# A block of attention and experts on eight cores: biases added at the reading of the products instead of by products of their own, and the second norm's chain rearranged over three engines

## The chip, the cores and the metric

The kernel runs as one program on the 8 cores of one Trainium2 chip. Each core takes 256 of the 2048 tokens and reads the 256 tokens ahead of them (the halo) again, so that no core waits for another. The metric is the device time in microseconds of the slowest core, as a median of several executions.

## What is computed

The reference, cut to what matters (2048 tokens, 128 channels, 16 heads of 8 channels, 8 experts of which each token uses 2):

```python
xn = layernorm(x)
# attention branch
h = ln1(xn)
q, k, v = split(h @ qkv_w + qkv_b)
scores[delta] = q . shift(k, delta) * scale + pos_bias   # delta: 0..32, 48, 64, 96, 128, 192
out = softmax(scores) applied to shift(v, delta)
x1 = xn + (out * sigmoid(h @ gate_w + gate_b)) @ out_w + out_b
attn = x1 + gelu(ln2(x1) @ fc1_w + fc1_b) @ fc2_w + fc2_b
# expert branch
w = top 2 of softmax(xn @ router_w.T + router_b)
ffn = sum over e of w[e] * (act(xn @ gate_up[e] + bias[e]) @ down[e] + down_bias[e])
y = x + attn + ffn
```

## The kernel before

Each core holds four tiles of 128 tokens: 0 and 1 are the halo, 2 and 3 its own. Every engine has its own hand-written list of instructions in the program's order, and semaphores tie the lists together; nothing is reordered by a tool. TensorE's order is the list at the end of its block: keys and values of the tiles (`keys_values`, L792), router logits (L822), near scores (L813), gate and token-wise q (`gate_and_q`, L799 to L803), values by head (L830), then the experts' first products (L847) mixed with the near values (`near_values`, L888) and the maxima (`maxima_to_tokens`, L875).

Attention has two parts. The near one (shifts 0 to 32) works with blocks of 32 queries and windows of 64 keys: TensorE adds the scores onto a band of position biases that ScalarE copied into PSUM (`band_out`, L363; for the first core's first block VectorE adds a mask at L557), VectorE takes maxima (L563), subtracts (L568) and transposes (L574) after ScalarE's exponent (L419). The far one (shifts 48, 64, 96, 128, 192) needs k and v shifted along the tokens, which lie on the partitions. So `far_evac` (L397, ScalarE) copies k and v of two tiles from PSUM to `kvf`, twice; SyncE waits for both (L207) and starts six transfers from `kvf` to `kvf` (L212, L214). They stand in SyncE's queue behind all the loads of weights, of which the two of `fc_sb` (L203, L204) are the last. When all six have landed, GpSimd forms q times k for the two own tiles (`far_scores`, L305), VectorE sums (`far_score_sum`, L633), and the chain goes over nfar (L639), nall (L644, which waits for L875's result), the exponent (L462), the sums of values (L651 to L681), the transposes (L926) and the last expert's first products (L847) to attn_ps (L934) and x1 (L707).

The biases of k, v and of q by token: k and v are left with no bias on v (it is added later, L699), and the bias of k and q comes from a product of its own (`add_row`, L747), whose weights are 40 rows of ones and whose other side is `bias_row`: row 0 holds the biases as rounded by ScalarE (L382), row 32 the rest, from GpSimd (L261). The first `keys_values` waits for that row (`bias_done`). `add_row` runs in front of each of the two `keys_values` and of the q products in `gate_and_q`.

The end: after x1 come the second norm's statistics (L711, L714), ScalarE's root (L471), VectorE's reciprocal (L719) and the normed tiles z2 (L723), two transposes (L943), the scaled h2_t (tile 0 by VectorE, L727; tile 1 by ScalarE, L475), the first feed-forward products (L951), GELU (L479) and the second (L960). In between, VectorE clips the experts' up halves (`clip`, L579) and multiplies them with their gates (`times_gate`, L589), GpSimd multiplies with the routing weights (`times_weight`, L323), and TensorE adds each expert's output (`experts_out`, L860). The last addition waits for all eight of these (L734). Semaphores that the change touches: `qtok_done` (q_tok ready), `rs2_done` (L719), `z2_done`, `z2_tr` (transposes), `h2_a`, `h2_b`, `far_ev`.

`zeros(n, b)` (L752) issues n products of zeros, 128x512 in bf16, into bank b; nothing reads what they write.

## Time and profile before

| | us |
|---|---|
| median of 3 runs | 48.41 (48.32 to 48.75) |
| profiled execution, its own time | 48.99 |
| span of its slowest core, core 0 | 47.1 |
| time around the span | 1.9 |
| spans of all cores | 47.1, 45.3, 44.8, 46.2, 44.9, 46.2, 46.3, 45.9 |

The span runs from a core's first instruction to its last. Starts are microseconds from the span's start. In a chain of waits, each row is what the row below it waited for. PE is TensorE, DVE VectorE, ACT ScalarE, POOL GpSimd, SP SyncE; a q behind a name is its queue. Two instructions of a row marked x2 are pipelined, so that its time is less than the sum of both. A float32 product of TensorE shows as two matmuls.

### The profile page before, as it was taken

To read this page: it belongs to the slowest core of one execution; us is meant where nothing else is said; L and a number is where in the kernel's file an instruction comes from. 1 tells how busy PE (TensorE), PEld (TensorE's weight loads), DVE (VectorE), ACT (ScalarE), POOL (GpSimd) and SP (SyncE) were. 2 spreads that over 40 slices of the span, in tenths; PEclk is the share of its full clock that TensorE was granted. 3 is DMA by queue.
4 is the path that set the end of the run, shared out by engine and by line. 5 is a ranking of instruction groups with operands and counts; after the bars stand their busy time and mean duration, and the time that the engine had idled before them with its cause. 6 is when DMAs were issued, how large, how long until landed. Compare 5 with 4: busy or idle time off the path is not lost.

```text
span 47.1 us, 1045 instructions; the slowest of 8 cores (44.8 to 47.1 us)
## 1 busy us (share of the span) xinstructions
PE 39.8 (85%) x363; PEld 28.4 (60%) x363; DVE 32.0 (68%) x91; ACT 28.9 (61%) x62; POOL 26.1 (55%) x47
## 2 busy tenths in 40 slices
PE   0999895729999999996899999999999837999900
PEld 0333144319788859692898798678792404889800
DVE  2005974994440499899899789999999999603220
ACT  0560409999907945939962569997798395392000
POOL 1990009289738980309998839980969755340000
PEclk9999999999755899999999999999999999999999
DMA  0399499979995098910000299500000000000011
GB/s 0 50 301 115 121 260 189 153 184 414 406 377 195 12 210 245 270 46 14 0 7 7 70 275 327 230 10 0 0 0 0 7 0 0 0 0 14 0 56 56
DMA packets 3654, 5.44 MB, mean 115 GB/s; under 512 B 560, under 2 KB 2752, under 8 KB 3648
## 3 DMA queue, kind: packets, MB, share of 16 engines
q1 hardware_dynamic: 3184, 5.02, 39.6%
q10 hardware_dynamic: 432, 0.34, 2.5%
q8 instruction: 3, 0.05, 0.4%
q14 instruction: 3, 0.02, 0.2%
q0 software_dynamic: 32, 0.00, 0.0%
HBM read 4.31 MB, written 0.14 MB: 94 GB/s over the span
## 4 chain that ended last, share of the span: by engine, by line
PE 58%; DMA 12%; DVE 9%; ACT 7%; issue 4%; POOL 2%; SPq 1%; ACTq 0%
PE ps L847 14%; DMA wa<-in_w_first 12%; PE ps L813 9%; PE ps L888 8%; PE ps L792 7%; PE ps L951 4%; PE ps L960 4%; ACT vbd L438 3%; DVE th L589 3%; PE ps L860 3%; DVE z L723 2%; PE ps L747 2%; PE ps L830 2%; POOL bias_row L261 2%; PE ps L803 1%
## 5 line engine op out<-in xcount | busy, mean ns | idle before, releaser
L323 POOL TENSOR_TENSOR act_w<-th,w_rep 128x256 f32<-128x256 f32 x8 | 6.2, 786 | 3.7 <-DVE th L589 3.7
L847 PE MATMUL ps<-xn_t,gu 128*128 128x256 f32 x32 | 8.1, 392 | 0.0
L847 PEld LDWEIGHTS ps<-xn_t,gu 128*128 128x128 f32 x32 | 5.7, 189 | 1.0 <-ACT up L430 0.3
L752 PE MATMUL ps<-warm 128*128 128x512 bf16 x12 | 5.0, 587 | 1.2 <-DVE warm L497 1.2
L430 ACT ACTIVATE up<-ps,up_bias 128x256 f32<-128x256 f32 x8 | 3.8, 479 | 2.1 <-PE ps L847 2.1
L860 PE MATMUL ps<-act_w,down_sb 128*128 128x256 f32 x16 | 4.7, 399 | 0.3 <-POOL act_w L323 0.2
L813 PE MATMUL ps<-kbd,qm 128*128 128x256 f32 x16 | 4.6, 436 | 0.0
L563 DVE TENSOR_REDUCE nmax<-ps 128x8 f32<-128x512 f32 x4 | 2.7, 682 | 2.7 <-PE ps L813 2.6
L888 PE MATMUL ps<-vbd,prob_t 128*32 128x36 f32 x128 | 3.9, 199 | 0.5 <-ACT vbd L438 0.5
L589 DVE SCALAR_TENSOR_TENSOR th<-th,up 128x256 f32<-128x256 f32 x8 | 4.1, 546 | 0.1
L888 PEld LDWEIGHTS ps<-vbd,prob_t 128*32 128x32 f32 x128 | 3.7, 112 | 0.8 <-ACT vbd L438 0.8
L813 PEld LDWEIGHTS ps<-kbd,qm 128*128 128x128 f32 x16 | 3.7, 236 | 0.7
L305 POOL TENSOR_TENSOR prod<-q_tok,kvf 128x640 f32<-128x640 f32 x2 | 3.1, 1546 | 1.2 <-DMA kvf<-kvf 1.2
L860 PEld LDWEIGHTS ps<-act_w,down_sb 128*128 128x128 f32 x16 | 2.7, 189 | 1.7 <-POOL act_w L323 1.5
L424 ACT ACTIVATE th<-ps,wa 128x256 f32<-128x256 f32 x8 | 3.6, 477 | 0.0
L752 PEld LDWEIGHTS ps<-warm 128*128 128x128 bf16 x12 | 1.5, 134 | 3.5 <-issue 1.7
L792 PE MATMUL ps<-wa,h_t 128*128 128x256 f32 x8 | 3.2, 540 | 0.0
L419 ACT ACTIVATE prob<-prob 128x512 f32<-128x512 f32 x4 | 2.4, 626 | 1.2 <-DVE prob L568 1.1
L574 DVE STREAM_TRANSPOSE prob_t<-prob 128x512 f32<-128x512 f32 x4 | 2.8, 702 | 0.2 <-ACT prob L419 0.2
L568 DVE TENSOR_TENSOR prob<-ps,nmax 128x512 f32<-128x512 f32 x4 | 2.7, 677 | 0.0
L509 DVE BATCH_NORM_STATS2 stats<-xo 128x6 f32<-128x128 f32 x2 | 0.5, 284 | 2.9 <-DMA xo<-in_x_own 2.9
L338 POOL TENSOR_SCALAR up<-up 128x256 f32<-128x256 f32 x2 | 2.1, 1066 | 0.4 <-ACT up L430 0.4
(143 smaller groups left out, 84.5 us busy)
## 6 DMA issues: line engine op xcount, KB each, us to landing
gu<-in_gate_up SPq DMA_DIRECT2D x2, 512.0 KB, 8.9
w_rep<-w_rows SPq DMA_DIRECT2D x2, 512.0 KB, 5.1
kvf<-kvf SPq DMA_DIRECT2D x3, 192.0 KB, 3.0
down_sb<-in_down SPq DMA_DIRECT2D x1, 512.0 KB, 10.0
fc_sb<-in_fc SPq DMA_DIRECT2D x2, 256.0 KB, 7.2
wa<-in_w_first SPq DMA_DIRECT2D x1, 211.0 KB, 5.8
cl<-in_late_consts SPq DMA_DIRECT2D x1, 196.0 KB, 5.7
xo<-in_x_own SPq DMA_DIRECT2D x1, 192.0 KB, 3.3
```

The source lines that it names most:

```text
L305: P.tensor_tensor(heads_prod[:, t], q_tok[:, t, :].rearrange("p (h d) -> p h d", d=HD).unsqueeze(1).to_broadcast([128, NFAR, HEADS, HD]), ...
L323: P.tensor_tensor(act_w[:, e, :], th[:, e, :], w_rep[:, e, :], ALU.mult).then_inc(S["act_done"], 1)
L424: A.activation(th[:, e, :], bank(B_GU[e % len(B_GU)], 0, OWN), ACT.Gelu_apprx_sigmoid, bias=col(C_GU + 2 * e)).then_inc(S["th_done"], 1)
L430: A.activation(up[:, e, :], bank(B_GU[e % len(B_GU)], OWN, 2 * OWN), ACT.Identity, bias=up_bias[:, e:e + 1]).then_inc(S["u_done"], 1)
L574: V.transpose(prob_t[:, SC_BLOCKS * b:SC_BLOCKS * b + SC_BLOCKS].rearrange("p s g w -> p (s g w)"), prob[:, b, :]).then_inc(S["probt_done" ...
L589: V.scalar_tensor_tensor(out=th[:, e, :], in0=th[:, e, :], scalar=TOP, in1=up[:, e, :], op0=ALU.min, op1=ALU.mult).then_inc(S["gu_act"], 1)
L752: last = E.matmul(bank(b), warm[:, 0:128], warm[:], start=True, stop=True, skip_group_check=True)
L792: last = E.matmul(bank(B_FAR[p], 2 * D * i, 2 * D * i + 2 * D), h_t[:, 128 * k:128 * k + 128], wa[:, D:3 * D], start=False, stop=True, ski ...
L813: last = E.matmul(sc[b][:, i].rearrange("p g w -> p (g w)"), qm[:, s].rearrange("p j r -> p (j r)"), kbd[:, :, BLOCK * s:BLOCK * s + WINDO ...
L847: last = E.matmul(bank(B_GU[e % len(B_GU)], OWN * half, OWN * half + OWN), gu[:, e, INNER * half:INNER * half + INNER], xn_t[:], start=Tru ...
L860: return E.matmul(bank(B_ACC, 0, OWN), down_sb[:, e, :], act_w[:, e, :], start=False, stop=(e == EXPERTS - 1), skip_group_check=True)
L888: last = E.matmul(O_NEAR[32 * g:32 * g + 32, t, VB * hg:VB * hg + VB], prob_t[:, s, hg, BLOCK * half:BLOCK * half + BLOCK], vbd[:, s + hal ...
```

## The change

- No `add_row`. The biases of q and k, repeated over 128 partitions, come with the gate's weights (`w_gate` is 192 KB instead of 64 KB); the v half of `kv_row` is zeros. `far_evac` is now VectorE's, a tensor_tensor that adds the row while it reads PSUM, ahead of the router's work on VectorE. For q, ScalarE still scales and copies (`q_copied`), and GpSimd adds the scaled row (`qtok_done`).
- The band of the first bank comes in full for each core (`first_consts` is 256 KB instead of 144 KB), so that VectorE's mask (L557) goes.
- TensorE: both `keys_values` stand ahead of the logits; `maxima_to_tokens` stands behind the last `near_values`; `near_values` now alternates between two blocks in its innermost loop.
- GpSimd: `nmax_m` stands between the two `far_scores`; after the fifth `times_weight` it norms tile 1 of z2, which was VectorE's.
- VectorE: `times_gate(5)` takes the place of `clip(6)`, which comes after z2.
- TensorE's end: three products of zeros ahead of the z2 transposes and two behind them; `experts_out(5)` goes from behind the transposes to behind the fc1 products.

The diff, cut to its core (semaphore names and most unchanged lines are left out):

```diff
+        q_row_s = sb("q_row_s", [128, D])
-        wg = sb("wg", [128, D])
+        wgr = sb("wgr", [128, 4 * D])
+        wg, q_row, kv_row = wgr[:, 0:D], wgr[:, D:2 * D], wgr[:, 2 * D:4 * D]
...
-                sp.dma_start(wg[:], w_gate).then_inc(S["wg_in"], 16)
+                sp.dma_start(wgr[:, 0:3 * D], w_gate).then_inc(S["wg_in"], 16)
...
-                pool.dma_start(row_raw[:], row).then_inc(S["row_in"], 16)
-                P.memset(bias_row[:].bitcast(fp32), 0.0).then_inc(S["bias_zero"], 1)
-                P.memset(ones[:].bitcast(fp32), 1.0)
+                P.memset(wgr[:, 3 * D:], 0.0).then_inc(S["row_zero"], 1)
...
-                pool.wait_ge(S["row_hi"], 1)
-                pool.wait_ge(S["bias_zero"], 1)
-                P.tensor_tensor(bias_row[32:33, :], row_raw[:], bias_row[0:1, :].bitcast(fp32), ALU.subtract
-                                ).then_inc(S["bias_done"], 1)
-                pool.wait_ge(S["bias_done"], 1)
-                pool.wait_ge(S["bias_done"], 1)
+                pool.wait_ge(S["wg_in"], 16)
+                link(P.tensor_scalar(q_row_s[:], q_row, SCALE, None, ALU.mult))
...
                 pool.wait_ge(S["gate_tanh"], 1)
                 P.tensor_scalar(gate_t[:], gate_t[:], 0.5, 0.5, ALU.mult, ALU.add).then_inc(S["gate_done"], 1)
-                for t in range(OWN_TILES):
-                    far_scores(t)
+                pool.wait_ge(S["q_copied"], 1)
+                P.tensor_tensor(q_tok[:], q_tok[:], q_row_s[:].unsqueeze(1).to_broadcast([128, OWN_TILES, D]), ALU.add
+                                ).then_inc(S["qtok_done"], 1)
+                far_scores(0)
                 pool.wait_ge(S["near_max"], SC_BANKS)
                 P.tensor_tensor(nmax_m[:].rearrange("p s g j -> p (s g) j"),
                                 nmax[:].rearrange("p s g -> p (s g)").unsqueeze(2).to_broadcast([128, BLOCKS * HG, J]),
                                 cb[:, C_JM:C_JM + J].unsqueeze(1).to_broadcast([128, BLOCKS * HG, J]), ALU.mult
                                 ).then_inc(S["nmask_done"], 1)
+                far_scores(1)
...
-                for e in range(EXPERTS):
+                for e in range(5):
+                    times_weight(e)
+                pool.wait_ge(S["stats2"], 1)
+                pool.wait_ge(S["rs2_done"], 1)
+                P.tensor_scalar(z2[:, 1, :], x1[:, 1, :], mv[:, 1, 0:1], rs[:, 0, 1:2], ALU.subtract, ALU.mult
+                                ).then_inc(S["z2_pool"], 1)
+                for e in range(5, EXPERTS):
...
-                    A.copy(sc[b].rearrange("p s g w -> p s (g w)"), ca[:, A_BAND:A_BAND + HG * WINDOW].unsqueeze(
-                        1).to_broadcast([128, SC_BLOCKS, HG * WINDOW])).then_inc(S["band_done"], 1)
+                    band = ca[:, A_BAND:A_BAND + HG * WINDOW].unsqueeze(1).to_broadcast([128, SC_BLOCKS, HG * WINDOW])
+                    if b == 0:
+                        band = ca[:].rearrange("p (s n) -> p s n", s=SC_BLOCKS)
+                    A.copy(sc[b].rearrange("p s g w -> p s (g w)"), band).then_inc(S["band_done"], 1)
...
-                act.wait_ge(S["bias_zero"], 1)
-                act.wait_ge(S["row_in"], 16)
-                A.copy(bias_row[0:1, :], row_raw[:]).then_inc(S["row_hi"], 1)
-                def far_evac(p):
-                    act.wait_ge(S["far_ps"], p + 1)
-                    A.copy(kvf[:, 8 * p:8 * p + 5:4].rearrange("p s k n -> p s (k n)"),
-                           bank(B_FAR[p]).rearrange("p (s n) -> p s n", s=2)).then_inc(S["far_ev"], 1)
-                far_evac(0)
-                far_evac(1)
-                          ).then_inc(S["qtok_done"], 1)
+                          ).then_inc(S["q_copied"], 1)
...
-                dve.wait_ge(S["ca_in"], 16)
-                dve.wait_ge(S["band_done"], 1)
-                V.tensor_tensor(sc[0][:, 0, :, 0:BLOCK], sc[0][:, 0, :, 0:BLOCK],
-                                ca[:, A_START:A_START + BLOCK].unsqueeze(1).to_broadcast([128, HG, BLOCK]), ALU.add
-                                ).then_inc(S["start_done"], 1)
+                def far_evac(p):
+                    dve.wait_ge(S["far_ps"], p + 1)
+                    V.tensor_tensor(kvf[:, 8 * p:8 * p + 5:4].rearrange("p s k n -> p s (k n)"),
+                                    bank(B_FAR[p]).rearrange("p (s n) -> p s n", s=2),
+                                    kv_row.unsqueeze(1).to_broadcast([128, 2, 2 * D]), ALU.add).then_inc(S["far_ev"], 1)
+
+                dve.wait_ge(S["wg_in"], 16)
+                dve.wait_ge(S["row_zero"], 1)
+                far_evac(0)
+                far_evac(1)
...
                 clip(5)
-                clip(6)
+                times_gate(5)
                 dve.wait_ge(S["sd2_done"], 1)
                 V.reciprocal(rs[:, 0, 0:OWN_TILES], sd[:, 0, 0:OWN_TILES]).then_inc(S["rs2_done"], 1)
-                times_gate(5)
                 dve.wait_ge(S["rs2_done"], 1)
-                for t in range(OWN_TILES):
-                    V.tensor_scalar(z2[:, t, :], x1[:, t, :], mv[:, t, 0:1], rs[:, 0, t:t + 1], ALU.subtract, ALU.mult
-                                    ).then_inc(S["z2_done"], 1)
+                V.tensor_scalar(z2[:, 0, :], x1[:, 0, :], mv[:, 0, 0:1], rs[:, 0, 0:1], ALU.subtract, ALU.mult
+                                ).then_inc(S["z2_done"], 1)
+                clip(6)
                 times_gate(6)
...
-                def add_row(out_ap, c0):
-                    E.matmul(out_ap, ones[0:40, :], bias_row[0:40, c0:c0 + D].unsqueeze(1).to_broadcast([40, 2, D]),
-                             start=True, stop=False, skip_group_check=True)
-                    add_row(bank(B_FAR[p]).rearrange("p (i n) -> p i n", i=2)[:, :, 0:D], D)
-                                        wa[:, D:3 * D], start=False, stop=True, skip_group_check=True)
+                                        wa[:, D:3 * D], start=(i == 0), stop=True, skip_group_check=True)
...
-                    add_row(bank(B_GATE, OWN, 2 * OWN).rearrange("p (t n) -> p t n", t=OWN_TILES), 0)
+                    E.matmul(bank(B_GATE, 0, OWN), wg, h_t[:, HALO:], start=True, stop=True)
-                        last = E.matmul(out_ap, h_t[:, HALO + 128 * t:HALO + 128 * t + 128], wq, start=False, stop=True,
-                                        skip_group_check=True)
+                        last = E.matmul(out_ap, h_t[:, HALO + 128 * t:HALO + 128 * t + 128], wq, start=True, stop=True)
...
-                    if b == 0:
-                        pe.wait_ge(S["start_done"], 1)
-                        pe.wait_ge(S["qtok_done"], 1)
+                        pe.wait_ge(S["q_copied"], 1)
...
-                    for s in range(SC_BLOCKS * b, SC_BLOCKS * b + SC_BLOCKS):
-                        g, t = s % 4, s // 4
-                        for hg in range(HG):
-                            for half in range(2):
+                    for hg in range(HG):
+                        for half in range(2):
+                            for s in range(SC_BLOCKS * b, SC_BLOCKS * b + SC_BLOCKS):
+                                g, t = s % 4, s // 4
...
-                pe.wait_ge(S["bias_done"], 1)
                 keys_values(0)
+                keys_values(1)
                 logits()
-                keys_values(1)
                 pe.wait_ge(S["kbd_dve"], 2)
...
                 experts_in(1)
                 experts_in(2)
-                maxima_to_tokens()
                 near_values(2)
                 near_values(3)
+                maxima_to_tokens()
                 experts_in(3)
...
                     experts_out(e)
-                pe.wait_ge(S["z2_done"], OWN_TILES)
-                for t in range(OWN_TILES):
+                pe.wait_ge(S["u_done"], EXPERTS)
+                pe.wait_ge(S["th_done"], EXPERTS)
+                zeros(3, 1)
+                for t, name in enumerate(("z2_done", "z2_pool")):
+                    pe.wait_ge(S[name], 1)
                     E.transpose(bank(B_Z2[t], 0, 128), z2[:, t, :], ident).then_inc(S["z2_tr"], 1)
-                experts_out(5)
+                zeros(2, 0)
                 pe.wait_ge(S["h2_a"], 1)
                 pe.wait_ge(S["h2_b"], 1)
                 pe.wait_ge(S["fc1_in"], 16)
-                pe.wait_ge(S["u_done"], EXPERTS)
-                pe.wait_ge(S["th_done"], EXPERTS)
                 for f in range(FC):
                     E.matmul(bank(B_FC1[f], 0, OWN), fc1_sb[:, 128 * f:128 * f + 128], h2_t[:],
                              start=True, stop=True).then_inc(S["fc1_ps"], 1)
-                for e in range(6, EXPERTS):
+                for e in range(5, EXPERTS):
                     last = experts_out(e)
...
-        start = np.full((128, BLOCK), 0.0 if core else CLOSED, f32)
-        return np.concatenate([band.reshape(128, -1), start], axis=1)
+        first = band.copy()
+        if core == 0:
+            first[:, :, 0:BLOCK] = CLOSED
+        return np.concatenate([first.reshape(128, -1), band.reshape(128, -1)], axis=1)
-        "w_first": np.concatenate([qkv_w, per_channel, headmask, jmask], axis=1), "w_gate": a["L0_attn_gate_w"],
-        "row": qkv_b[None, 0:2 * D], "router": a["L0_ffn_router_weight"].T,
+        "w_first": np.concatenate([qkv_w, per_channel, headmask, jmask], axis=1), "w_gate": np.concatenate([a["L0_attn_gate_w"], rows(qkv_b[0:D]), rows(qkv_b[D:2 * D])], axis=1),
+        "router": a["L0_ffn_router_weight"].T,
```

TensorE before, from the fifth expert's output to the end (xo is the identity, z the normed z2, fc_sb the two feed-forward weights):

```order
L860 MATMUL ps<-act_w,down_sb 128x256 x5
L943 MATMUL ps<-xo,z 128x128 x2
L860 MATMUL ps<-act_w,down_sb 128x256
L951 MATMUL ps<-h_t,fc_sb 128x256 x4
L860 MATMUL ps<-act_w,down_sb 128x256 x2
L960 MATMUL ps<-hid,fc_sb 128x128 x8
```

and after the change:

```order
L847 MATMUL ps<-act_w,down_sb 128x256 x5
L744 MATMUL ps<-warm 128x512 x3
L932 MATMUL ps<-xo,z 128x128 x2
L744 MATMUL ps<-warm 128x512 x2
L938 MATMUL ps<-h_t,fc_sb 128x256 x4
L847 MATMUL ps<-act_w,down_sb 128x256 x3
L947 MATMUL ps<-hid,fc_sb 128x128 x8
```

The sixth output has left its place behind the transposes, and zeros (warm) stand on both sides of these.

VectorE before, behind the second norm's statistics (mv), up to the scaled half tile h_t (here h2_t):

```order
L714 BN_AGGR mv<-stats 128x2 x2
L579 TENSOR_SCALAR up<-up 128x256 x2
L719 RECIPROCAL rs<-sd 128x2
L589 SCALAR_TENSOR_TENSOR th<-th,up 128x256
L723 TENSOR_SCALAR z<-x,mv,rs 128x128 x2
L589 SCALAR_TENSOR_TENSOR th<-th,up 128x256
L727 TENSOR_SCALAR h_t<-ps,wa 128x128
L579 TENSOR_SCALAR up<-up 128x256
```

and after:

```order
L711 BN_AGGR mv<-stats 128x2 x2
L576 TENSOR_SCALAR up<-up 128x256
L586 SCALAR_TENSOR_TENSOR th<-th,up 128x256
L716 RECIPROCAL rs<-sd 128x2
L718 TENSOR_SCALAR z<-x,mv,rs 128x128
L576 TENSOR_SCALAR up<-up 128x256
L586 SCALAR_TENSOR_TENSOR th<-th,up 128x256
L723 TENSOR_SCALAR h_t<-ps,wa 128x128
L576 TENSOR_SCALAR up<-up 128x256
```

One clip has moved from ahead of the reciprocal rs to behind z, and one of the two z is gone.

GpSimd before, from the far products (prod) to the routing products (act_w):

```order
L305 TENSOR_TENSOR prod<-q_tok,kvf 128x80x8 x2
L331 TENSOR_TENSOR nmax_m<-nmax,wa 128x128
L338 TENSOR_SCALAR up<-up 128x256 x2
L311 TENSOR_TENSOR prod<-expo,kvf 128x80x8
L315 TENSOR_TENSOR prod<-prod 128x32x8
L316 TENSOR_TENSOR prod<-prod 128x16x8
L317 TENSOR_TENSOR ofar<-prod 128x128
L323 TENSOR_TENSOR act_w<-th,w_rep 128x256 x8
```

and after:

```order
L319 TENSOR_TENSOR q_tok<-q_tok,q_row_s 128x256
L296 TENSOR_TENSOR prod<-q_tok,kvf 128x80x8
L324 TENSOR_TENSOR nmax_m<-nmax,wa 128x128
L296 TENSOR_TENSOR prod<-q_tok,kvf 128x80x8
L332 TENSOR_SCALAR up<-up 128x256 x2
L302 TENSOR_TENSOR prod<-expo,kvf 128x80x8
L306 TENSOR_TENSOR prod<-prod 128x32x8
L307 TENSOR_TENSOR prod<-prod 128x16x8
L308 TENSOR_TENSOR ofar<-prod 128x128
L314 TENSOR_TENSOR act_w<-th,w_rep 128x256 x5
L340 TENSOR_SCALAR z<-x,mv,rs 128x128
L314 TENSOR_TENSOR act_w<-th,w_rep 128x256 x3
```

There is one more addition (q_tok) ahead of the far products, nmax_m parts them, and a z stands among the act_w.

## Rows read from the trace of the kernel before

**Rows 1.** Spans and mean granted clock of the cores.

```profile
core 0: 47.1 us, clock 0.964
core 1: 45.3 us, clock 1.000
...
core 5: 46.2 us, clock 1.000
```

**Rows 2.** Busy time by stretch, core 0; last columns PEclk, DMA share, GB/s.

```profile
7.00:10.00 3.00, 1.59 (x9) 0.99 (x9) 2.20 (x5) 2.94 (x6) 1.89 (x5) 1.00 1.04 166
...
12.00:14.00 2.00, 2.00 (x6) 1.60 (x6) 1.09 (x6) 0.98 (x3) 0.93 (x6) 0.58 1.04 390
```

**Rows 3.** Chain that ended last, core 0: start, us, what.

```profile
9.51 0.72 POOL bias_row L261
...
10.28 0.38 PE ps L747
...
12.38 2.00 PE ps L792 x4
```

**Rows 4.** Chain that ended last, core 5, same columns.

```profile
12.87 0.59 ACT kvf L397
...
16.90 3.76 DMA kvf<-kvf
...
23.95 0.48 issue
...
38.63 0.43 PE ps L860 x2
...
41.19 0.86 PE ps L860 x4
```

**Rows 5.** Chain that ended last, core 1, same columns.

```profile
16.71 3.11 DMA kvf<-kvf
```

**Rows 6.** Busy time by stretch, core 5; columns as in rows 2.

```profile
8.00:9.00 1.00, 0.82 (x4) 0.42 (x4) 0.72 (x3) 0.99 (x4) 0.10 (x1) 1.00 1.01 147
...
14.00:15.00 1.00, 1.00 (x6) 0.62 (x4) 0.90 (x3) 1.00 (x4) 0.76 (x4) 1.00 0.70 244
...
18.00:19.00 1.00, 1.00 (x51) 0.91 (x41) 1.00 (x3) 0.45 (x2) 0.00 (x0) 1.00 1.12 235
```

**Rows 7.** Timeline, core 5, 36 to 42 us: start, us, engine, line.

```profile
36.26 0.57 DVE L579 TENSOR_SCALAR up<-up 128x256 f32<-128x256 f32 x2
...
36.59 1.28 ACT L473 ACT_TABLE_LOAD   x1
...
37.14 1.00 DVE L723 TENSOR_SCALAR z<-x,mv,rs 128x128 f32<-128x128 f32 x2
37.30 0.76 POOL L323 TENSOR_TENSOR act_w<-th,w_rep 128x256 f32<-128x256 f32 x1 [0.82 <-DVE th L589]
...
38.56 0.41 DVE L727 TENSOR_SCALAR h_t<-ps,wa 128x128 f32<-128x128 f32 x1
38.67 0.46 ACT L475 ACTIVATE h_t<-ps,wa 128x128 f32<-128x128 f32 x1 [0.58 <-PE ps L943]
...
39.23 1.97 PE L951 MATMUL ps<-h_t,fc_sb 128*128 128x256 f32 x8 [0.16 <-issue]
```

**Rows 8.** Four lines of core 5: duration ns min/median/max.

```profile
L723 DVE TENSOR_SCALAR z<-x,mv,rs x2: 334/538/741, 37.1 to 37.4; 128x128 f32<-128x128 f32 x2
...
L589 DVE SCALAR_TENSOR_TENSOR th<-th,up x8: 397/417/944, 31.6 to 39.5; 128x256 f32<-128x256 f32 x8
...
L255 POOL TENSOR_SCALAR xn<-xo,rs,xn_shift x2: 453/454/454, 7.0 to 7.4; 128x128 f32<-128x128 f32 x2
...
L568 DVE TENSOR_TENSOR prob<-ps,nmax x4: 646/680/692, 15.2 to 20.2; 128x512 f32<-128x512 f32 x4
```

**Rows 9.** Timeline, core 5, two earlier places, columns as in rows 7.

```profile
6.13 0.59 PE L752 MATMUL ps<-warm 128*128 128x512 bf16 x2
...
23.85 0.41 POOL L331 TENSOR_TENSOR nmax_m<-nmax,wa 128x128 f32<-128x128 f32 x1
```

22 lines of the change are left out of this document (8 added, 14 removed).

## The prediction

> **What bounds the kernel now.** I read the cores' spans first, then the stretches of busy time with the granted clock, then the chain of waits of two cores, then the transfers. The profiled execution took 48.99 us; the slowest core spans 47.1, which leaves 1.9 around it. The median of the runs shown, 48.41, is 0.6 lower.
>
> Two things make a core late. Core 0 has a mean clock of 0.964 and core 5 of 1.000, yet core 5 is only 0.9 us shorter (47.1 against 46.2) [rows 1]. On core 0 TensorE worked 1.59 of 3 us between 7 and 10, while it waited for the bias row, and from 12 to 14 its clock is 0.58, so mostly at the lower of its two levels, 1.2 GHz; its four products of the second key and value pair then take 2.00 us [rows 2, 3].
>
> Core 5 never slows. Its chain goes from ScalarE's second copy of k and v (it ends at 12.87 + 0.59 = 13.46) over SyncE's six issues to a transfer that lands at 16.90 + 3.76 = 20.66 [rows 4]. On core 1 the same landing is at 16.71 + 3.11 = 19.82 [rows 5]. Take the landing from the span: 46.2 - 20.7 = 25.5 on core 5, 45.3 - 19.8 = 25.5 on core 1. So on an undisturbed core the end is the landing of the shifted keys plus 25.5 us, whatever TensorE does before it. The question of this change is therefore what it does to that landing, and to the 25.5 us behind it.
>
> What sets the landing? Core 5's DMA engines are at a share of 1.01 from 8 to 9, 0.70 from 14 to 15 and 1.12 from 18 to 19 [rows 6]. The shifts stand behind all weights in one queue, and apart from a hole of 0.3 us the engines have work until shortly before the landing. I read that as: the queue's bytes decide, and the time of the first issue hardly does.
>
> **The front.** The row's own work goes: 0.72 us of GpSimd and products of 0.38 us in front of both pairs [rows 3], 0.72 + 2 x 0.38 = 1.5 us that TensorE gains by the second pair; the logits stand behind it too. VectorE now reads the pairs out. Its nearest row, 512 columns from PSUM with a second operand, takes 0.68 us against 0.59 for ScalarE's copy [rows 8, 4]; two of them hold the router's work by 1.4 us, which was ahead of TensorE and GpSimd by the same 1.5. So the near part and the issue of the shifts come about 1.5 us earlier, TensorE's list too. None of that passes the landing, by the reading above: gain 0 at the end, and TensorE will instead stand idle before the last near values, whose transpose waits on VectorE behind the first far sum. If the landing does follow the issue, the 1.5 us come through whole; this is a rival below.
>
> **The bytes.** The gate's transfer grows by 128 KB, the band's by 112, the row's 1 KB goes: 239 KB. At 390 GB/s, the rate of 12 to 14 on core 0 [rows 2], that is 0.61 us. If the hole of 0.3 us is filled, 0.3 remain; on an engine without a hole all 0.61. I take 0.45. The ends: none of it (a transfer nobody waits for), and 239 KB at the 147 GB/s of 8 to 9 [rows 6], 1.6 us. The band's bytes share the engines with the first weights, which only core 0 waits for.
>
> **The far scores.** The landing starts GpSimd's two products; nmax_m now stands between them. It takes 0.41 us [rows 9], so the second product is that much later. But VectorE's second sum did not start until 0.48 us of unexplained idle were over [rows 4], roughly while nmax_m ran. If that idle goes, the sum starts +0.0 later; if it stays, +0.4. I take 0.1. The added q_tok addition on GpSimd (two tiles at 0.45 by the nearest row [rows 8], 0.9 us) lies in its wait for the landing, and costs all 0.9 only if the landing came that much earlier. The maxima behind the last near values cost nothing as long as TensorE has finished them before nfar, which the second far sum still precedes.
>
> **The second norm.** Before: clips 5 and 6 (0.57 for both), reciprocal, gate 5, both z tiles from 37.14, 1.00 us [rows 7]. The two tiles took 334 and 741 ns [rows 8]: the second ran against GpSimd's act_w, 37.30 to 38.06 [rows 7]. Then gate 6, h2_t on VectorE 38.56 to 38.97, on ScalarE 38.67 to 39.13, and the feed-forward products start at 39.23 [rows 7].
>
> After: tile 0 still starts at about 37.1, since the gate stays ahead of it and is 0.1 us longer than the clip that left. Two courses:
> - Nobody blocks. z ends at 37.5, GpSimd's tile at 37.7, clip 0.28 and gate 0.41 end at 38.2, h2_t at 38.6. ScalarE cannot start before its table is in, at 36.59 + 1.28 = 37.87, plus 0.2 for its dummy; it ends at 38.5. The products start at 38.6, 0.6 earlier.
> - They block as in the 741 ns. z to 37.5, GpSimd's tile 0.45 behind it to 37.9, clip to 38.2, act_w 0.76 to 38.9, gate 0.41 to 39.3, h2_t to 39.7: 0.5 later. The change takes the clip into the path and pushes act_w into the gate.
>
> I take +0.15, nearer to the blocked course, because the rows show blocked instructions of 741 and 944 ns [rows 8].
>
> The Trainium skill (SBUF — State Buffer, "Who interferes with whom") says that a two-port tensor_scalar of VectorE, or one with two SBUF inputs, and a GpSimd instruction that reads SBUF shut each other out for a whole instruction, while reads of PSUM do not. By it the second course holds and the sum would be 0.35 us higher; it speaks against handing a tile to GpSimd here, because the two tiles then can't run side by side. By this rule, the 334 and 741 ns agree.
>
> **The last outputs.** Output 5 stood in the wait ahead of the products, 0.43 us, with 0.16 of idle left behind it [rows 4]. Now three outputs stand between the two feed-forward layers instead of two, which took 0.86 [rows 4], so 0.43 each: +0.43 at the end, since GELU works close behind each product (an activation of 128 columns takes 0.46 [rows 7]) and is done while the outputs run: TensorE alone is late. The five zero products take 0.3 us each at most (0.59 for two [rows 9]). Three lie behind the fifth output, in the wait for z that follows it, two more in the wait for h2_t: 0, and up to 0.3 if the tiles come early. Sum of the end: 0.15 + 0.43 = 0.58, from -0.2 to +1.0.
>
> **The sum.** Core 5: 46.2 + 0.45 + 0.10 + 0.58 = 47.3, plus 1.9 around it 49.2. Core 0's detour by the lower clock should be gone, as TensorE no longer waits for the row, so such a core falls back to the same rule. Against the profiled 48.99 that is +0.2, against the median 48.41 +0.8: the slowest undisturbed core of the profile, 46.2, stands for 48.1, so the median of the runs must lie between it and core 0's case. A measurement tells about 1% here.
>
> **Rivals.**
> - *The issue decides the landing* (faster). For it: six issues in a row, and the chain runs over them. Against it: the DMA shares and the 3.76 us to landing on core 5. Then 46.2 - 1.5 + 0.1 + 0.58 + 1.9 = 47.3. Chance 0.2.
> - *The bytes go under and the end does not block* (no change). The hole takes them, h2_t gains 0.6, the sixth output gives back 0.43: 46.2 + 0.15 + 0.1 - 0.2 + 1.9 = 48.2, within 1% of the median. Chance 0.22.
> - *Clock* (slower still). TensorE, 1.5 us ahead, now waits about 1 us before the last near values. On core 0, a wait of such a size came before the fall to 1.2 GHz. If it falls there, two experts' products behind it (eight matmuls of such a shape take 1.97 us [rows 7]) take twice that; half of the 2 us I give to room that TensorE has there: 49.2 + 1.0 = 50.2. It decides from the point where the wait exceeds that of core 0. Against it: on core 5 TensorE also waited (products of 0.82 in the us from 8 [rows 6]) and its mean clock is 1.000. Chance 0.08.
> - *My forecast*, 49.2, with a range of its own of 48.7 to 49.9: chance 0.5.
>
> **Range and chances.** From 47.4, near the first rival, to 50.1, near the third. Faster by over 1% (below 47.93): the first rival, 0.2. Within 1% (to 48.89): the second, and a little of my forecast, 0.25. Slower: the rest, 0.55.
>
> **What would show it.** Right: shifts issued near 12 us, landing no earlier than before (about 21 on the slowest core), TensorE idle before the last near values, VectorE's first gate behind z2 or its clip stretched to 0.7 us or more, feed-forward products at landing + 18.8 (before: 39.23 - 20.66 = 18.6), second layer 3.2 us behind the first instead of 2.8 (41.19 + 0.86 - 39.23). Wrong: a landing 1 us or more earlier; a clean 334 ns z beside GpSimd's; fewer than 3 us between the layers; a clock below 1 in a later stretch.

## The result, and the profile after

The changed kernel is slower. Its median is 50.05 us (49.88 to 51.65, four runs) against 48.48 (48.32 to 48.75) for the kernel before on the same chip; the ratio is 1.031 (95%: 1.024 to 1.037). The forecast had the sign and not the size: 49.2. Every ratio here leaves out the executions in which the cores of one die took longer at a lower clock than the other die's, and those over 1.5% above the fastest of their kernel; a run without a ratio had too few left.

The profiled execution took 50.08 us. Spans and mean granted clock of two of its cores, to be read beside [rows 1]:

```profile
core 4: 46.4 us, clock 1.000
core 5: 48.2 us, clock 0.965
```

The slowest core is core 5. The chain that ended last on it (start, us, what) answers to [rows 4]:

```profile
10.88 0.36 DVE kvf L549
...
12.10 0.73 SPq L211
...
15.52 6.70 DMA kvf<-kvf
...
25.89 0.91 DVE sfar L630
...
38.86 1.01 POOL z L340
...
40.84 1.97 PE ps L938 x8
42.80 1.29 PE ps L847 x6
44.10 1.80 PE ps L947 x16
```

Four things are to be seen. The first issue stands at 12.10; it was at 13.5 on this core, so the front is ahead by 1.4 us as forecast. The last shift lands at 15.52 + 6.70 = 22.22, where it was 20.66: it takes 6.70 us where it took 3.76 [rows 4]. GpSimd's z is in the chain with 1.01 us. And between the two feed-forward layers lie 44.10 - 40.84 = 3.26 us, as forecast (3.2).

The measure that I use from here on is the start of GpSimd's first far product (L296, before L305), which starts 0.16 to 0.17 us behind the landing on all cores of before and after; I call it the far product. On the eight cores of before the far product starts at 21.2, 20.0, 19.5, 20.9, 19.6, 20.8, 20.0 and 20.5 us, mean 20.3; after at 20.9, 21.4, 21.7, 21.2, 20.6, 22.4, 21.4 and 21.9, mean 21.4. From there to the end it took 25.3 us before, on the six cores whose clock had not fallen early, and 25.8 after on all eight. So of the mean span's growth (45.8 to 47.3) 1.1 us lies ahead of the far product and 0.5 behind it; the last 0.2 were the detours of cores 0 and 6 before, which are gone.

What the DMA engines did meanwhile, in three stretches of core 5; the last three numbers of a row are PEclk, DMA share and GB/s. Before:

```profile
4.00:10.00 6.00, 5.02 (x20) 2.38 (x19) 5.13 (x22) 4.03 (x10) 2.41 (x7) 1.00 0.94 159
10.00:14.00 4.00, 4.00 (x21) 3.49 (x21) 2.21 (x10) 3.48 (x9) 2.85 (x9) 1.00 1.00 382
14.00:18.00 4.00, 4.00 (x62) 3.00 (x64) 3.90 (x9) 3.37 (x8) 3.09 (x8) 1.00 0.95 225
```

and after:

```profile
4.00:10.00 6.00, 5.36 (x23) 3.07 (x23) 4.93 (x21) 3.45 (x8) 2.75 (x8) 1.00 0.93 191
10.00:14.00 4.00, 4.00 (x22) 3.36 (x20) 3.62 (x13) 3.27 (x10) 1.98 (x7) 1.00 0.96 338
14.00:18.00 4.00, 3.51 (x85) 2.92 (x85) 3.74 (x10) 3.31 (x8) 1.65 (x5) 1.00 1.09 247
```

The engines are about as busy in each of the three stretches, and move about twice as much in the second as in the first. 390 GB/s, the rate by which I priced the bytes, is that of the best 4 us.

Just ahead of the landing they are not full. Before (landing at 20.66):

```profile
19.00:20.00 1.00, 0.71 (x5) 0.26 (x3) 1.00 (x2) 0.95 (x3) 0.00 (x0) 1.00 0.18 52
```

and after (landing at 22.22), with the stretch in which the kernel before had its hole [rows 6] ahead of it:

```profile
14.00:15.00 1.00, 0.51 (x4) 0.49 (x4) 1.00 (x4) 0.86 (x2) 0.80 (x3) 1.00 1.07 387
...
20.00:21.00 1.00, 1.00 (x13) 0.88 (x7) 0.73 (x2) 0.83 (x2) 0.54 (x1) 1.00 0.25 83
21.00:22.00 1.00, 1.00 (x7) 0.59 (x6) 0.00 (x0) 0.89 (x3) 0.00 (x0) 1.00 0.06 18
```

A share of 0.06 is what one busy engine of the sixteen makes. I read the last part of a landing from it as a wait for one or a few engines that lag. Over the eight cores, the share of a stretch of 0.5 us last reaches one half at 18.95 before and 19.63 after (middle of the stretch), and the landings follow 1.2 and 1.6 us later. Of the 1.1 us, some 0.7 are the bulk of the queue and some 0.4 a longer lag. Which engines lag, and why, is not shown.

The end on core 5 (timeline), beside [rows 7]:

```profile
38.71 0.34 DVE L718 TENSOR_SCALAR z<-x,mv,rs 128x128 f32<-128x128 f32 x1
38.86 1.00 POOL L340 TENSOR_SCALAR z<-x,mv,rs 128x128 f32<-128x128 f32 x1 [0.94 <-DVE rs L716]
38.98 0.28 DVE L576 TENSOR_SCALAR up<-up 128x256 f32<-128x256 f32 x1
...
39.37 0.42 DVE L586 SCALAR_TENSOR_TENSOR th<-th,up 128x256 f32<-128x256 f32 x1
...
39.91 0.33 PE L932 MATMUL ps<-xo,z 128*128 128x128 f32 x1 [0.47 <-POOL z L340]
...
40.28 0.46 ACT L467 ACTIVATE h_t<-ps,wa 128x128 f32<-128x128 f32 x1 [0.73 <-PE ps L932]
```

GpSimd's tile takes 1.00 us against 0.45 for its like [rows 8], and ends with VectorE's gate (39.86 and 39.79). Of the two courses the blocked one came, with GpSimd as the one that is blocked and not VectorE: VectorE's z, clip and gate keep their durations. The Trainium skill (SBUF — State Buffer, "Who interferes with whom") says that whoever issues first keeps the shared ports for its whole instruction; the trace agrees so far as VectorE's z was under way when GpSimd's began, and its clip and gate followed with no more than 0.11 us between them.

### The profile page after: what moved, and what is told of

The parts are those of the page before. It is cut to its first block, busy times and chain, and to the rows that moved or that the text cites. A ratio compares the mean times of both kernels' runs of the same rounds, so it can differ in the third digit from the quotient of the medians.

```text
span 48.2 us, 1044 instructions; the slowest of 8 cores (46.4 to 48.2 us)
## 1 busy us (share of the span) xinstructions
PE 38.9 (81%) x365; PEld 27.0 (56%) x365; DVE 32.8 (68%) x91; ACT 27.2 (57%) x59; POOL 26.5 (55%) x47
## 4 chain that ended last, share of the span: by engine, by line
DVE 27%; DMA 26%; PE 16%; issue 8%; SPq 7%; POOL 6%; ACT 4%; DVEq 0%; POOLq 0%
DMA kvf<-kvf 14%; DMA wa<-in_w_first 12%; SPq L211 4%; PE ps L938 4%; PE ps L947 4%; DVE th L586 4%; POOL prod L296 3%; DVE qm L535 3%; PE ps L847 3%; SPq L213 3%; DVE ofar L668 2%; DVE kvf L549 2%; POOL z L340 2%; DVE kbd L543 2%; DVE sfar L630 2%
## 5 line engine op out<-in xcount | busy, mean ns | idle before, releaser
L834 PE MATMUL ps<-xn_t,gu 128*128 128x256 f32 x32 | 9.6, 446 | 0.0
L834 PEld LDWEIGHTS ps<-xn_t,gu 128*128 128x128 f32 x32 | 6.8, 225 | 1.4 <-issue 0.3
L744 PE MATMUL ps<-warm 128*128 128x512 bf16 x17 | 6.4, 527 | 1.2 <-DVE warm L489 1.2
L875 PE MATMUL ps<-vbd,prob_t 128*32 128x36 f32 x128 | 2.6, 201 | 3.4 <-DVE prob_t L571 2.9
L875 PEld LDWEIGHTS ps<-vbd,prob_t 128*32 128x32 f32 x128 | 2.3, 113 | 4.1 <-DVE prob_t L571 3.0
L800 PE MATMUL ps<-kbd,qm 128*128 128x256 f32 x16 | 3.9, 388 | 0.5 <-ACT ps L366 0.5
L630 DVE TENSOR_REDUCE sfar<-prod 128x80 f32<-128x720 f32 x2 | 1.8, 904 | 3.6 <-POOL prod L296 3.6
L744 PEld LDWEIGHTS ps<-warm 128*128 128x128 bf16 x17 | 2.1, 128 | 3.7 <-issue 1.7
L296 POOL TENSOR_TENSOR prod<-q_tok,kvf 128x640 f32<-128x640 f32 x2 | 3.1, 1536 | 1.8 <-DMA kvf<-kvf 1.8
L800 PEld LDWEIGHTS ps<-kbd,qm 128*128 128x128 f32 x16 | 2.9, 189 | 1.0 <-ACT qm L395 0.6
```

What stands on the lines that cost most here:

```text
L296: P.tensor_tensor(heads_prod[:, t], q_tok[:, t, :].rearrange("p (h d) -> p h d", d=HD).unsqueeze(1).to_broadcast([128, NFAR, HEADS, HD]), ...
L630: V.tensor_reduce(sfar[:, t], prod[:, t], AX.X, ALU.add).then_inc(S["sfar_sum"], 1)
L744: last = E.matmul(bank(b), warm[:, 0:128], warm[:], start=True, stop=True, skip_group_check=True)
L800: last = E.matmul(sc[b][:, i].rearrange("p g w -> p (g w)"), qm[:, s].rearrange("p j r -> p (j r)"), kbd[:, :, BLOCK * s:BLOCK * s + WINDO ...
L834: last = E.matmul(bank(B_GU[e % len(B_GU)], OWN * half, OWN * half + OWN), gu[:, e, INNER * half:INNER * half + INNER], xn_t[:], start=Tru ...
L875: last = E.matmul(O_NEAR[32 * g:32 * g + 32, t, VB * hg:VB * hg + VB], prob_t[:, s, hg, BLOCK * half:BLOCK * half + BLOCK], vbd[:, s + hal ...
```

## The experiments

Sixteen kernels ran, in batches of four on one chip each. In the table, "far" is the mean over the eight cores of the profiled execution of the first far product's start; "issue" is the mean end of SyncE's last shift issue; "rest" is the median of far product to end. "Median" counts every execution of a kernel. Each line's ratio is against the kernel before in the same batch.

| kernel | issue | far | rest | median us | ratio (95%) |
|---|---|---|---|---|---|
| before | 17.7 | 20.3 | 25.3 | 48.48 | |
| after | 15.9 | 21.4 | 25.8 | 50.05 | 1.031 (1.024 to 1.037) |
| bytes_on_before | 17.9 | 21.0 | 25.3 | 51.22 | none |
| after_without_bytes | 15.7 | 20.3 | 25.8 | 48.88 | 1.008 (1.001 to 1.015) |
| after_band_bytes | 16.0 | 21.2 | 25.8 | 49.66 | 1.038 (1.026 to 1.050) |
| after_gate_bytes | 15.8 | 21.2 | 25.8 | 49.45 | 1.030 (1.016 to 1.045) |
| after_bytes_last | 16.0 | 21.6 | 25.9 | 50.37 | 1.046 (1.024 to 1.067) |
| after_bytes_more | 16.3 | 22.4 | 25.9 | 52.08 | 1.065 (1.049 to 1.081) |
| after_issue_late | 17.5 | 21.6 | 25.9 | 50.68 | 1.028 (1.016 to 1.039) |
| after_tail_of_before | 16.1 | 21.7 | 25.1 | 50.26 | 1.021 (1.011 to 1.032) |
| after_z2_back | 16.0 | 21.7 | 25.6 | 49.82 | 1.026 (1.016 to 1.036) |
| after_nmax_back | 16.2 | 21.4 | 25.6 | 50.10 | 1.030 (1.015 to 1.044) |
| before_tensor_order | 17.6 | 20.5 | 25.3 | 48.92 | 0.998 (0.992 to 1.005) |
| before_fc_behind | 17.7 | 20.0 | 25.3 | 47.90 | 0.966 (0.957 to 0.975) |
| after_fc_behind | 16.0 | 20.6 | 25.8 | 49.04 | 1.023 (1.012 to 1.034) |
| before_weights_behind | 18.0 | 20.8 | 25.3 | 49.49 | 1.017 (1.002 to 1.032) |
| front_after_tail_before_weights_behind | 15.9 | 18.3 | 25.7 | 46.31 | 0.958 (0.949 to 0.966) |
| combined | 16.1 | 18.5 | 25.6 | 46.46 | 0.958 (0.951 to 0.965) |

Four profiles have the bytes, the queue and the issue of the changed kernel (after, tail, z2, nmax); their "far" is 21.4, 21.7, 21.7 and 21.4. So a mean of eight cores from one profile is good to about 0.2 us, and 21.54 is the best value for those bytes. Means over cores 0 to 3 or 4 to 7 alone lie between 21.2 and 22.0 in them.

The recorded texts name their theories by a word: bytes or amount (every KB ahead of the shifts delays the landing), place (it matters where in the queue it stands), mixing (shifts that are issued while the loads still run are slowed by them).

### Whose fault is the landing

**bytes_on_before.** Only the two transfers of the kernel before grow:

```diff
-N_A = A_START + BLOCK
+N_A = 2 * HG * WINDOW
...
-        wg = sb("wg", [128, D])
+        wgr = sb("wgr", [128, 3 * D])
+        wg = wgr[:, 0:D]
...
-                sp.dma_start(wg[:], w_gate).then_inc(S["wg_in"], 16)
+                sp.dma_start(wgr[:], w_gate).then_inc(S["wg_in"], 16)
...
```

> The kernel before, with the two larger transfers alone: the gate's 192 KB and the band's 256 KB are loaded, and what is new in them is read by nobody. Before took 48.48 us, after 50.05; the first far product, which starts when the shifts have landed, came 1.2 us later after the change (mean of the cores, 20.2 to 21.4). Theory bytes: the 239 KB alone bring this, so 49.5 to 49.9 us and the far product at 21.2 to 21.6. Rival mixing (the shifts, issued 1.5 us earlier, meet the loads and are slowed by them, and the bytes cost only the 0.45 us of the forecast): 48.8 to 49.1.

The far product moved from 20.3 to 21.0 with the issue where it was. On core 5 (chain of waits; before 16.90 + 3.76):

```profile
16.59 4.86 DMA kvf<-kvf
```

0.7 us, between the two theories' 1.2 and 0.45; with 0.2 us on each mean it decides for neither. The time says little: 49.33 to 52.34 us in five executions.

**after_without_bytes.** The reverse:

```diff
-                sp.dma_start(wgr[:, 0:3 * D], w_gate).then_inc(S["wg_in"], 16)
+                sp.dma_start(wgr[:, 0:D], w_gate).then_inc(S["wg_in"], 16)
...
-                P.memset(wgr[:, 3 * D:], 0.0).then_inc(S["row_zero"], 1)
+                P.memset(wgr[:, D:], 0.0).then_inc(S["row_zero"], 1)
...
-                    if b == 0:
-                        band = ca[:].rearrange("p (s n) -> p s n", s=SC_BLOCKS)
...
```

> The changed kernel, with the gate's transfer back at 64 KB and the band's at 128 KB: the rows for q, k and v are filled with zeros by GpSimd, and every block takes the same band, so the biases of q and k and the first core's mask are left out of the computation. Instructions otherwise as after. Theory bytes: the far product is back at 20.2 or earlier and the time at 50.05 - 1.2 = 48.8 to 48.9 us (the tail of the change, about +0.5, stays). Rival mixing: the issue is still at 12 us, so the landing stays near 21, and 49.5 us or more. Rival issue decides: 48.9 less a further 1 us or more, 47.5 to 47.9.

Theory bytes was right. The far product is back at 20.3 and the median at 48.88; this kernel issues the shifts 2 us earlier than before and gets nothing for it. Its core 5, chain and one stretch:

```profile
14.71 5.16 DMA kvf<-kvf
```

```profile
14.00:18.00 4.00, 3.69 (x86) 2.69 (x84) 3.73 (x8) 3.19 (x9) 3.38 (x8) 1.00 1.09 193
```

From 14 to 18 the engines have mostly the shifts left and move only 193 GB/s at full share: the shifts themselves (896 KB in six transfers) are as dear a part of the queue as its first stretch. Taking out 256 KB (the 239 of the change, the old mask's 16 and the old row's 1) gave 21.54 - 20.33 = 1.2 us. By the measure of the result section the bulk of the queue ends at 18.7 in this kernel and the landing follows 1.5 us later. So the bytes move the bulk by 1.0 us, and the lag ahead of the landing is the longer one (1.5 instead of 1.2) already without them; what lengthens it in the kernels with the early issue is not shown.

**after_band_bytes, after_gate_bytes, after_bytes_last.** Half of the bytes each, by one of the two edits of after_without_bytes alone; and with both of them all 256 KB at another place, as a load behind fc2.

```diff
                 sp.dma_start(fc2_sb[:], fc2).then_inc(S["fc2_in"], 16)
+                sp.dma_start(more_sb[:], more).then_inc(S["more_in"], 16)
```

> The changed kernel with the gate's transfer back at 64 KB (the rows for q, k and v are zeros from GpSimd, so these biases are left out), the band at 256 KB. The two transfers together moved the far product by 1.1 us (20.33 without their bytes, 21.43 with, means of the cores). Theory amount (every KB ahead of the shifts costs the same): half of it, far product at 20.9, about 49.5 us. Theory place (the band shares the engines with the first weights, in the stretch at 150 to 180 GB/s): far product at 21.1 to 21.4. Rival (the band's bytes are hidden there): 20.4.

> The changed kernel with the band at 128 KB (every block takes the same band, the first core's mask is left out), the gate's transfer at 192 KB. Theory amount: far product at 20.9, about 49.5 us. If the band's bytes are the dear ones: 20.5 to 20.7; if the gate's rows are: 21.1 to 21.4.

> The changed kernel without the bytes of the gate and the band (as in the run without both, same parts left out), and in their place one load of 256 KB that nobody reads, last in SyncE's queue of loads, directly ahead of the shifts. Theory amount: the landing moves as with the bytes in front, far product near 21.4, 50.0 us. Theory place (in front, bytes cost 150 to 230 GB/s, at the back 390 GB/s): 256 KB / 390 GB/s = 0.67 us, far product near 21.0, 49.5 us.

Half of the bytes cost 0.9 (band) and 0.8 us (gate), all 1.2, and 256 KB at the back 1.3. So neither transfer is the dear one, and place does not help: the rival that the back is cheap, 21.0, missed by 0.6 (by 0.4 on cores 4 to 7, whose mean clock was 0.96 or more). Nor is it strictly the same for each KB: the two halves together would make 1.7.

**after_bytes_more.** The changed kernel with this load added.

> The changed kernel, whole, plus one load of 256 KB that nobody reads, last in SyncE's queue of loads. Theory amount (about 1.1 to 1.3 us for every 256 KB ahead of the shifts, wherever they stand): far product at 22.6 to 22.8 (after 21.5), 51.1 us. Theory place (at the back 390 GB/s): 22.1, 50.7 us. Rival (the first 256 KB were dear because they tipped the landing from one limit to another): 21.5 to 21.8.

22.4: 0.86 us for the next 256 KB, between the two theories and not the rival. Cores 0 to 3 of this profile have 22.1, the forecast of place, and cores 4 to 7 have 22.8, that of amount, so it decides for neither. Over 512 KB the price is 2.1 us, 250 GB/s.

**after_issue_late.** SyncE waits for `greater_done` too.

```diff
                 sp.wait_ge(S["far_ev"], 2)
+                sp.wait_ge(S["greater_done"], 1)
```

> The changed kernel, in which SyncE waits for one more thing before the shifts: VectorE's greater, which ends at 13.3 on core 5, so that the first issue starts at 13.3 to 13.6 as before the change, instead of at 11.8. So far: far product at 21.0 with the bytes on the kernel before (issue at 13.9), 21.4 and 21.7 with the same bytes and the early issue. Theory mixing (shifts issued into the loads are slowed and slow them): the far product comes earlier by 0.3 to 0.6 than the 21.5 of after, about 49.5 us. Theory bytes alone: 21.4 to 21.7, 50.0 us. Rival issue decides: 22.9 or more.

The last issue ends 1.5 us later and the far product, over all eight cores, does not move (21.6 against 21.54). That the issue decides fell with it: that would be 22.9 or more. Mixing is not excluded. Cores 0 to 3 of this profile had a granted clock of 0.81 from 12 to 26 us, and their far product stands at 22.05; on cores 4 to 7, at full clock there, it stands at 21.1, inside the 20.9 to 21.2 of mixing and just below the lowest such mean of the four profiles above. Core 5 is one of these; its last shift is issued 1.39 us later than after's 15.52 + 6.70 and lands 1.28 us earlier:

```profile
16.91 4.03 DMA kvf<-kvf
```

So the same bytes cost 0.7 us on the kernel before and 1.2 on the changed one, and a part of the difference, up to 0.5 us, may be the earlier issue. These runs do not settle it: the ratio, 1.028 (1.016 to 1.039) against 1.031, allows both.

### The bytes out of the way

**before_fc_behind, after_fc_behind.** The two feed-forward loads move behind the shifts.

```diff
-                sp.dma_start(fc1_sb[:], fc1).then_inc(S["fc1_in"], 16)
-                sp.dma_start(fc2_sb[:], fc2).then_inc(S["fc2_in"], 16)
                 sp.wait_ge(S["far_ev"], 2)
...
+                sp.dma_start(fc1_sb[:], fc1).then_inc(S["fc1_in"], 16)
+                sp.dma_start(fc2_sb[:], fc2).then_inc(S["fc2_in"], 16)
                 sp.wait_ge(S["wt_done"], 1)
```

> The kernel before, with the two loads of the feed-forward weights (512 KB together, not needed before 39 us) issued behind the shifts instead of ahead of them. Theory bytes: what stands ahead in the queue decides the landing; at the 390 GB/s of the rows, 512 KB less are 1.3 us, bounded by the last issue at 16.9 plus some 2 us, so 47.1 to 47.6 us. Rival (the six shifts, 896 KB, are bound by their own transfers once the last is issued): 48.3 to 48.5.

> The changed kernel with the two loads of the feed-forward weights (512 KB) issued behind the shifts. On the kernel before this gave 48.73 to 47.15 us, and there every core then landed 2.1 to 2.4 us behind the last issue. Here the last issue ends 1.8 us earlier (15.9), so theory bytes: the far product comes 1.3 us earlier or more, 20.1 on the mean, 48.6 us; the landing stays 4 us behind the last issue. Rival (the landing follows the last issue once the weights are out of the way): 18.1 and 46.7 us.

The kernel before gains: 0.966 (from the two executions that count in the ratio, 47.12 and 47.19 us, the 47.15 of the second text). Now every core's far product starts 2.1 to 2.4 us behind the last issue. Before, four cores had 2.1 to 2.3 and four 2.7 to 3.5. So there is a second limit, the last issue plus about 2.2 us, and half of the cores of before stood at it already. The changed kernel gains 0.9 us at the landing and stays 4.7 behind its last issue, short of the 1.3 expected: on its core 2 the far product even came at 22.4. There packets of 2 KB, the size of a row of the feed-forward weights, run from 18.5 on between those of 1 KB, the size of a row of the shifts.

**front_after_tail_before_weights_behind.** The changed kernel with the edits of after_tail_of_before (below), and all late weights behind:

```diff
-                sp.dma_start(down_sb[:], down).then_inc(S["down_in"], 16)
-                sp.dma_start(db[:], down_bias).then_inc(S["db_in"], 16)
                 sp.dma_start(xt_sb[:], xt).then_inc(S["xt_in"], 16)
-                sp.dma_start(outw[:], out_w).then_inc(S["outw_in"], 16)
-                sp.dma_start(fc1_sb[:], fc1).then_inc(S["fc1_in"], 16)
-                sp.dma_start(fc2_sb[:], fc2).then_inc(S["fc2_in"], 16)
                 sp.wait_ge(S["far_ev"], 2)
...
+                sp.dma_start(down_sb[:], down).then_inc(S["down_in"], 16)
+                sp.dma_start(db[:], down_bias).then_inc(S["db_in"], 16)
+                sp.dma_start(outw[:], out_w).then_inc(S["outw_in"], 16)
+                sp.dma_start(fc1_sb[:], fc1).then_inc(S["fc1_in"], 16)
+                sp.dma_start(fc2_sb[:], fc2).then_inc(S["fc2_in"], 16)
                 sp.wait_ge(S["wt_done"], 1)
```

> Front of the changed kernel, its far order, the end of the kernel before, and the loads of the down weights, their bias, the output weights and the feed-forward weights (1.09 MB) issued behind the shifts. Theory bytes: 1.09 MB less ahead of the shifts are 2.7 us at 390 GB/s, down to the floor of last issue plus 2.1 us seen on the kernel before, 16.0 + 2.1 = 18.1; far product at 18.3 to 19.0, end 25.1 behind it, 45.6 to 46.2 us. Rival mixing (as in the changed kernel with the feed-forward weights behind, where the far product came only 0.8 earlier, not 1.3 or more): far product at 19.8 to 20.3, 47.5 us. Rival (the chain behind the landing is no longer the longest, and the near part or the late weights hold the end): far product early, but more than 25.5 us from it to the end.

46.31 us, ratio 0.958: the far product at 18.3, 2.4 behind the last issue on the mean. This is where the front's 1.5 us are worth something. Theory bytes was right on the landing, and the last rival on what comes behind: the rest is 25.7 instead of 25.1, because VectorE still has scores of the near part to do. The landing is so early that the q_tok addition now counts too: on five cores GpSimd starts the far product 0.26 to 0.43 us behind the landing and not 0.16. Its core 4, whose first far product starts at 18.0:

```profile
18.78 0.65 DVE L554 TENSOR_REDUCE nmax<-ps 128x8 f32<-128x512 f32 x1
19.46 0.69 DVE L559 TENSOR_TENSOR prob<-ps,nmax 128x512 f32<-128x512 f32 x1
20.07 0.70 DVE L565 STREAM_TRANSPOSE prob_t<-prob 128x512 f32<-128x512 f32 x1
20.70 0.86 DVE L624 TENSOR_REDUCE sfar<-prod 128x80 f32<-128x720 f32 x1
```

**before_weights_behind.** The same move on the kernel before.

> The kernel before, with the loads of the down weights, their bias, the output weights and the feed-forward weights (1.09 MB) behind the shifts. With the feed-forward weights alone the far product came at 20.0 (2.1 to 2.4 behind the last issue on every core), 47.15 us. Theory floor (last issue plus 2.1 to 2.4 is what is left): no further gain, 19.9 to 20.1, 47.0 to 47.3 us; against the 18.3 of the run with the new front, whose last issue ends 1.8 us earlier, that is what the new front is worth once the bytes are gone. Rival (bytes go on counting): 19.0, 46.2 us.

Neither theory: 49.49 us, and a ratio of 1.017 whose interval (1.002 to 1.032) reaches almost to 1: no gain, and probably a loss. Five cores are at the floor (2.1 to 2.6 behind the last issue), but cores 2 and 4 land 4.4 behind it, and core 7, whose clock was at half from 12 to 18, issues only at 17.0. Core 2, stretches and chain:

```profile
12.00:14.00 2.00, 2.00 (x10) 1.77 (x10) 0.93 (x6) 1.50 (x6) 0.98 (x5) 1.00 0.00 0
...
18.00:20.00 2.00, 1.97 (x78) 1.43 (x73) 2.00 (x5) 1.20 (x4) 0.00 (x0) 1.00 0.93 175
```

```profile
17.17 4.90 DMA kvf<-kvf
```

The engines are empty from 12 to 14 and have the shifts alone from 15 to 19, at 229 GB/s. By 19.5 all but three of the shifts' 896 packets of 1 KB have started; the three start between 20.5 and 21.5, among packets of 4 KB of the down weights, which run from 19. On core 4 all 896 have started by 18.5, and the landing is at 21.2. From the first issue to the landing, cores 2 and 4 move 520 and 560 KB beside the shifts, the six other cores 50 to 140. So on these two cores the late weights were under way before the last shifts had landed; on the 16 of the two kernels with the same weights behind and the issue about 2 us earlier the far product came no later than 2.7 us behind the last issue. That the weights held the shifts up is likely and not shown, and what decides it is open.

### The end and the far part

**after_tail_of_before.** z2, clip(6), gate 5, sixth output and zeros as before; on TensorE:

```diff
-                zeros(3, 1)
...
-                zeros(2, 0)
+                experts_out(5)
                 pe.wait_ge(S["h2_a"], 1)
...
-                for e in range(5, EXPERTS):
+                for e in range(6, EXPERTS):
```

> The changed kernel with the second norm and all behind it as before: both tiles of z2 on VectorE, clip(6) and times_gate(5) in their old places, the sixth expert's output back behind the transposes, no zero products. The profile after puts first feed-forward product to second layer at 3.26 us instead of 2.8, and landing to first feed-forward product at +0.06. Theory: 50.05 - 0.5 = 49.5 us. Rival (the tail costs nothing that the other cores' spread would not hide): 50.0. Rival (z2 on VectorE also saves the blocked 1.01 us of GpSimd): 49.0.

The rest falls from 25.8 to 25.1: the new end costs 0.70, of which 2.92 - 2.48 = 0.44 lie between the first weight loads of the two layers (the sixth output) and 0.26 between the far product and the feed-forward. The median, 50.26, does not show it, as this profile's landings were later by 0.25 and its slowest core's far product came at 22.8; the ratio is 1.021 against 1.031, with intervals that overlap.

**after_z2_back.** Only z2, clip(6) and gate 5 as before.

```diff
-                V.tensor_scalar(z2[:, 0, :], x1[:, 0, :], mv[:, 0, 0:1], rs[:, 0, 0:1], ALU.subtract, ALU.mult
-                                ).then_inc(S["z2_done"], 1)
+                for t, name in enumerate(("z2_done", "z2_pool")):
+                    V.tensor_scalar(z2[:, t, :], x1[:, t, :], mv[:, t, 0:1], rs[:, 0, t:t + 1], ALU.subtract, ALU.mult
+                                    ).then_inc(S[name], 1)
```

> The changed kernel with both tiles of z2 on VectorE and clip(6) and times_gate(5) in their old order; the zero products stay, and the sixth output stays behind the first feed-forward products. From the first far product to the first feed-forward product it took 18.43 us after and 18.17 with the whole old end. Theory: GpSimd's blocked z (1.01 us) is the 0.26, so 18.17 here, 2.92 between the two layers, and 25.55 from far product to end. Rival: the zero products ahead of the transposes are the 0.26, so 18.4 here.

As the theory said: 18.18 us from far product to feed-forward (its first weight load), against 18.43, rest 25.6. So the 0.26 are GpSimd's tile and the order around it, and the zero products cost nothing. VectorE's two tiles take, on core 4,

```profile
L714 DVE TENSOR_SCALAR z<-x,mv,rs x2: 334/539/744, 38.3 to 38.6; 128x128 f32<-128x128 f32 x2
```

the same pair as in [rows 8]: the second tile on VectorE is blocked too, but by 0.4 us, where GpSimd's is by 0.55. It ends 17.23 us behind the first far product, GpSimd's 17.49: that is the 0.26.

**after_nmax_back, before_tensor_order.** nmax_m behind both far products; and TensorE's new order of maxima and near values on the kernel before.

```diff
                 far_scores(0)
+                far_scores(1)
                 pool.wait_ge(S["near_max"], SC_BANKS)
...
                                 ).then_inc(S["nmask_done"], 1)
-                far_scores(1)
```

and, in the other kernel,

```diff
-                maxima_to_tokens()
                 near_values(2)
                 near_values(3)
+                maxima_to_tokens()
```

> The changed kernel with nmax_m behind both far products on GpSimd, as before. From the first far product to the end it took 25.3 us before, 25.8 after, 25.1 with the change's front and the old end; so the new order of the far products and of TensorE behind them seems to gain 0.18. Theory: nmax_m between the products is what gained it (the 0.48 us of idle ahead of the second sum is gone), so here 26.0 from far product to end. Rival: the gain is TensorE's order (maxima and near values), and nmax_m costs its wait: 25.7 or less.

> The kernel before, with only TensorE's order of the change at the near values: the maxima behind the last near values, and two blocks in turn in the innermost loop. With nmax_m back behind both far products on the changed kernel, VectorE's second sum started 3.15 us behind the first far product, against 3.61 on the kernel before and 3.53 after. Theory (TensorE's order did it): 3.15 here too, far product to end 24.87 instead of 25.30 us, 48.0 us. Rival (VectorE's near part is earlier with the new front and its last scores' transposes no longer get in the way): 3.6 and 25.30 as before.

Both of my theories fell. With nmax_m back the rest does not grow to 26.0 but falls to 25.6: the second sum starts 3.15 us behind the first far product instead of 3.52. So nmax_m between the products costs 0.37 at the sum and 0.25 at the end. And TensorE's order is not what took the idle away: on the kernel before it still stands, rest 25.3. The far sums of core 4 in after_nmax_back (far product at 22.1):

```profile
23.71 0.90 DVE L630 TENSOR_REDUCE sfar<-prod 128x80 f32<-128x720 f32 x1 [2.67 <-POOL prod L296]
...
25.20 0.90 DVE L630 TENSOR_REDUCE sfar<-prod 128x80 f32<-128x720 f32 x1
```

and in before_tensor_order (far product at 19.9):

```profile
21.61 0.90 DVE L633 TENSOR_REDUCE sfar<-prod 128x80 f32<-128x720 f32 x1 [0.35 <-POOL prod L305]
...
23.53 0.90 DVE L633 TENSOR_REDUCE sfar<-prod 128x80 f32<-128x720 f32 x1 [0.41 <-issue]
```

The rival's price for the latter was right (3.6 and 25.3), its reason remains only argued: what makes the 0.4 us in kernels with the old front is open.

**combined.** As the run with the new front and the weights behind, with the edit of after_nmax_back.

> As the run with the new front, the old end and the weights behind (46.31 us), with nmax_m behind both far products. There VectorE, not GpSimd, was late behind the landing: the second sum started 4.07 us behind the first far product, held by the last scores. Theory (VectorE's near part holds it): nothing gained, 46.2 to 46.4 us, end 25.5 to 25.8 us behind the far product. Rival (nmax_m between the products still costs its 0.27): 46.0 us.

46.46 us, 0.958: nothing gained over 46.31, as the theory said. VectorE is the late one there. Both versions beat the kernel before by 4%.

## Why the prediction was right or wrong, point by point

**What bounds the kernel: right, with one limit missed.** The end is the landing plus a fixed rest, 25.3 us before and 25.8 after, on every core whose clock did not fall early. That the issue "hardly does" decide the landing held for the change: the landing is where it was with the issue 2 us earlier (after_without_bytes), and 1.5 later (after_issue_late) it did not follow; whether the early issue made the bytes dearer is open. But I had read it from core 5, and half of the cores of before stood at the floor of the last issue plus some 2.2 us. With the weights behind, that floor is what counts.

**The front: right.** Issues near 12, TensorE ahead, and nothing of it at the end. The q_tok addition lies in GpSimd's wait for the landing, as forecast.

**The bytes: wrong, and this is the step that failed.** The term was 0.45; measured at the landing 1.1 between the two profiles and 1.2 over all. Two parts of it were wrong. I took 390 GB/s from a stretch of 2 us, though 147 GB/s stood in the rows beside it and was put away as the far bound. And I let a hole of 0.3 us take a part. On core 5 that hole was filled (14 to 15 us: a share of 0.70 before, 1.07 after), and the landing still came 1.6 us later. What the prediction did not see at all is the lag ahead of the landing, 1.2 us before and 1.6 after. By the average of the three stretches shown above for the kernel before, (6 x 159 + 4 x 382 + 4 x 225) / 14 = 242 GB/s, 239 KB are 1.0 us; the kernel before with the same bytes gave 0.7. The rival that the bytes go under fell with it.

**The far scores: wrong sign.** +0.10 forecast; the second sum started 3.52 us behind the first far product instead of 3.61, so -0.09, and with the old second norm (after_tail_of_before) the feed-forward products came 18.17 behind it instead of 18.37, so -0.20 there. The idle did go, but not because nmax_m moved: it goes with nmax_m in its old place too, and then 0.37 more is won.

**The second norm: right in sign, and near by luck.** +0.15 forecast. The far product to the feed-forward products took 18.43 instead of 18.37; with both tiles back on VectorE it took 18.18, so the new norm costs 0.25 to 0.26. The +0.15 was a weight between two courses, 0.6 earlier and 0.5 later, of which neither came at its size. The course was the blocked one, with GpSimd as the blocked engine; the clip stayed at 0.28 and the gate at 0.42, where I had expected a stretched clip or gate.

**The last outputs: right.** +0.43 forecast, +0.44 measured between the layers (2.92 against 2.48, from first weight load to first weight load); the zeros cost nothing.

**The clock: it fell, and this profile shows no price.** "A clock below 1 in a later stretch" was one of my signs of being wrong, and it came: on seven of eight cores, behind the wait before the last near values, as the rival said. In 24 to 26 us TensorE of core 5 worked 0.40 of 2 us, and from 26 to 28 its granted clock averaged 0.52, so it was almost all at 1.2 GHz:

```profile
24.00:26.00 2.00, 0.40 (x24) 0.40 (x26) 1.63 (x3) 0.00 (x0) 1.92 (x3) 1.00 0.85 301
26.00:28.00 2.00, 2.00 (x40) 1.70 (x34) 1.90 (x6) 0.03 (x1) 1.92 (x2) 0.52 0.87 133
```

Core 4, which kept 2.4 GHz, needs 46.4 - 20.6 = 25.8 us from far product to end, core 5 the same: behind a fall of that size the products have room. The rival's step from fall to price failed.

**The sum.** Behind the landing I had 0.10 + 0.15 + 0.43 = 0.68 and it is -0.20 + 0.26 + 0.44 = 0.5; ahead of it 0.45 and it is 1.1 to 1.2. With the right size of the one term core 5 would have come out at 46.2 + 1.1 + 0.5 = 47.8 and the time at 49.7. The rest of the miss is the base: I went from a profiled core at 46.2 (48.1 with what lies around it), while the runs' median was 48.4; over eight cores the slowest landing counts, and with all of them byte-bound each execution has another core that is late (in the three that count, the slowest core is 0.7 to 1.0 us above the mean of the eight).

## What to carry to other kernels

- When DMA engines are full from the first weights to shortly before the transfer that everything waits for, do not price added bytes by the best stretch of the queue (390 GB/s), and grant no holes. Its average (here 240 GB/s) came near for 256 and 512 KB (1.2 and 2.1 us measured); the runs spread from 0.7 us for 239 KB to 0.85 for 128, so the range has to be wide. "Only" 239 KB of rows that spare some products cost more than the products did.
- Look at the last stretch before a landing by itself: here a few engines lagged for 1.2 to 1.6 us when the rest were done.
- Look for what can go behind the transfer that matters before making its issue earlier. 1.09 MB of late weights moved behind the shifts, with the early issue, gave 4%; the early issue alone gave nothing, and the move alone gave 3% with 512 KB and gained nothing with all (1.7% slower, interval 0.2 to 3.2).
- Measure from the landing. The rest behind it repeated to 0.1 us over the cores and profiles where the clock had not fallen early or twice, so that steps of 0.1 to 0.4 us could be told apart where the medians could not show them.

## What the runs showed of the hardware that I had not expected

- On core 5 before, the engines moved 159 GB/s at a share of 0.94 from 4 to 10 us, and 382 at 1.00 in the next 4. With mostly the shifts from SBUF to SBUF left they moved 193 at 1.09 (after_without_bytes, core 5, 14 to 18), with the shifts alone 229 at 0.93 (before_weights_behind, core 2, 15 to 19).
- In the last 1 to 2 us before a landing the share of the 16 engines fell as low as that of a single one (0.06 on core 5 after, 21 to 22).
- With 896 KB in six transfers, no core of the 18 profiles started its far product less than 2.08 us behind the end of the last issue. In four of the five kernels with weights moved behind the shifts, 30 of 32 cores started it within 2.7; in the fifth, after_fc_behind, it took 3.5 to 6.2.
- With the late weights behind the shifts, two cores of before_weights_behind landed 2 us later than the others, with packets of the weights under way before their shifts had landed; none of the 16 in the two kernels with the earlier issue did.
- GpSimd's nmax_m (0.41 us) ran beside VectorE's sum in after_nmax_back, and the sum kept its 0.90 us. The Trainium skill (SBUF — State Buffer, "Who interferes with whom") says that a tensor_reduce of VectorE does not contend with GpSimd; this agrees, and speaks against nmax_m as the cause of the idle that I had blamed on it.
